# A fused Mamba and mixture-of-experts layer: the beginning put in another order

**Trace summary.** The page is one execution under the profiler, slowest core; times in us unless marked ns, Lnnn a source line. Parts: engine busy times, 40 slices in busy tenths (PEclk is TensorE's granted clock), DMA queues, the critical chain, the costliest instruction groups (busy, mean ns, idle before and its releaser), DMA issues.

```text
span 2714.3 us, 29033 instructions; the slowest of 8 cores (2698.0 to 2714.3 us)
## 1 busy us (share of the span) xinstructions
PE 1569.8 (58%) x7628; PEld 766.2 (28%) x7736; DVE 1909.0 (70%) x1490; ACT 1585.5 (58%) x2921; POOL 320.7 (12%) x290
## 2 busy tenths in 40 slices
PE   2625344543465545445645565556777777569995
PEld 1202111111132211112321232224444445326662
DVE  1197999997567999985789999979999941020003
ACT  4545666553468766546776676587777644234443
POOL 0000000000000000000007201001333203212220
PEclk9857577766787877767777788878998889689998
DMA  8399575777553443582211323242555487589975
GB/s 172 88 171 151 79 110 90 102 116 165 144 149 82 102 112 89 114 187 94 71 50 29 113 90 114 72 133 88 186 186 200 165 282 208 176 291 301 307 254 200
DMA packets 83695, 396.10 MB, mean 146 GB/s; under 512 B 21420, under 2 KB 30252, under 8 KB 55240
## 3 DMA queue, kind: packets, MB, share of 16 engines
q0 software_dynamic: 24544, 171.11, 30.0%
q1 hardware_dynamic: 58984, 223.05, 25.8%
HBM read 424.62 MB, written 123.64 MB: 202 GB/s over the span
## 4 chain that ended last, share of the span: by engine, by line
issue 35%; PE 22%; DMA 17%; DVE 15%; ACT 9%; POOL 1%; DVEq 1%; ACTq 0%; SPq 0%; POOLq 0%
PE ps_y L1564 6%; DVE abv L1100 6%; DVE hv L1089 4%; PE ps_c L1608 4%; PE ps_f L1479 4%; DMA xt<-x 3%; PE ps_a L1591 3%; DMA scr_y<-ysc,sinfo 3%; DMA bcrep<-scr_bc 3%; ACT abv L1374 2%; DMA wr<-scr_out 2%; DMA scr_x<-xt 2%; PE ps_f L1516 2%; DMA abv<-scr_y 1%; PE ps_f L1493 1%
## 5 line engine op out<-in xcount | busy, mean ns | idle before, releaser
L1089 DVE TENSOR_TENSOR_SCAN hv<-abv 128x2056 f16<-128x2056 f16 x256 | 1136.6, 4440 | 89.6 <-ACT abv L1374 71.4
L1374 ACT ACTIVATE abv<-ds,kc 128x512 f16<-128x512 f16 x1024 | 654.4, 710 | 72.8 <-DVE hv L1089 54.7
L1564 PE MATMUL ps_y<-abv,km 128*128 128x512 f16 x1024 | 356.1, 483 | 501.7 <-DVE abv L1100 500.1
L1079 DVE TENSOR_TENSOR abv<-ds,bcrep 128x2048 f16<-128x2048 f16 x256 | 309.2, 1208 | 51.6 <-PE ps_y L1564 27.3
L1100 DVE TENSOR_TENSOR abv<-hv,bcrep 128x2048 f16<-128x2048 f16 x256 | 312.1, 1219 | 6.4 <-DMA bcrep<-scr_bc 6.4
L1479 PE MATMUL ps_f<-xlnT,wr 128*128 128x512 bf16 x857 | 252.0, 448 | 80.2 <-ACT zr L1261 58.0
L1564 PEld LDWEIGHTS ps_y<-abv,km 128*128 128x128 f16 x1024 | 103.2, 111 | 684.4 <-issue 639.9
L986 DVE BATCH_NORM_STATS2 bst<-ps_f 128x6 f32<-128x512 f32 x11 | 7.7, 698 | 351.8 <-PE ps_f L1633 351.8
L1608 PE MATMUL ps_c<-wa,hT 128*128 128x512 bf16 x709 | 192.2, 424 | 45.8 <-ACT ysc L1352 25.4
L1340 ACT ACTIVATE hT<-ps_a,b 128x256 bf16<-128x256 f32 x304 | 126.2, 469 | 134.0 <-PE ps_a L1591 129.6
L1561 PE MATMUL ps_y<-xr,dd 128*128 128x512 f16 x64 | 32.7, 510 | 253.8 <-DVE zr L1107 253.8
(11 more groups left out here) (199 smaller groups left out, 2030.3 us busy)
## 6 DMA issues: line engine op xcount, KB each, us to landing
scr_e<-e_w POOLq DMA_DIRECT2D x30, 2048.0 KB, 19.9
wa<-scr_e POOLq DMA_DIRECT2D x56, 1024.0 KB, 6.4
wr<-scr_in SPq DMA_DIRECT2D x24, 1024.0 KB, 8.2
bcrep<-scr_e SPq DMA_DIRECT2D x24, 1024.0 KB
wa<-scr_e SPq DMA_DIRECT2D x20, 1024.0 KB
xt<-x SPq DMA_DIRECT2D x32, 512.0 KB, 5.7
bcrep<-scr_bc SPq DMA_DIRECT2D x32, 512.0 KB, 12.0
wr<-scr_out SPq DMA_DIRECT2D x14, 1024.0 KB, 7.8
```

Of the source, the lines that this page charges most:

```text
L1079: v.tensor_mul(bv[:, step % 2, :, 2:T + 2], wdt[:, s_ % 2, :].unsqueeze(1).broadcast_to((128, 4, T)), brep[:, 4 * j:4 * j + 4, :]).then_in ...
L1089: v.tensor_tensor_scan(hv[:].rearrange("p n t -> p (n t)"), av[:, step % 2].rearrange("p n t -> p (n t)"), bv[:, step % 2].rearrange("p n ...
L1374: inst = s.activation(av[:, step % 2, n, 2:T + 2], dtv[:, s_ % 2, :], ACT.Exp, scale=k_a[:, g, 4 * j + n:4 * j + n + 1])
L1564: inst = t.matmul(YB[:], k_eyh, bv[:, step % 2, n, 2:T + 2], start=False, stop=(j == 3 and n == 3))
```

**Timings so far.**

| | before |
|---|---|
| median of 3 runs, us | 2727.54 (2721.61 to 2768.41) |
| profiled execution, time / span, us | 2716.03 / 2714.3 |
| span of the 8 cores, us | 2698.0 to 2714.3 |
| mean granted TensorE clock of the 8 cores | 0.795 to 0.800 |
| VectorE / TensorE / ScalarE busy, share of the span | 70% / 58% / 58% |
| 0 to 17 us: DMA busy, data moved | 0.85, 154 GB/s |
| 17 to 55 us: DMA busy, data moved | 0.98, 195 GB/s |
| 133 to 147 us: DMA busy, data moved | 1.03, 286 GB/s |
| 1900 to 2714 us: TensorE busy, granted clock | 616.13 us, 0.89 |

**Task.**

```python
# attention part: a Mamba block on layernorm(x)
xz = jnp.einsum('bld,de->ble', x, in_proj_w); x_, z = jnp.split(xz, 2, axis=-1)
xc = conv1d(x_, conv_w, 4 taps, causal, per channel) + conv_b
x_ = jax.nn.silu(xc)
bcd = jnp.einsum('ble,ep->blp', x_, x_proj_w)       # 16 of B, 16 of C, 1 of dt
dt = jax.nn.softplus(bcd[..., -1:] * dt_w + dt_b)
h_t = exp(dt_t * A) * h_{t-1} + dt_t * x_t * B_t;  y_t = sum_n h_t * C_t
y = (y + x_ * D) * jax.nn.silu(z)
out = jnp.einsum('ble,ed->bld', y, out_proj_w)
# the layer
x = x + layernorm(mamba(layernorm(x)))
x = x + layernorm(moe(layernorm(x)))   # one shared and 15 routed experts, top 3
```

**Change tried.** Six things change in the first 150 us. The constants are loaded ahead of the rows. Blocks 2 and 3 of the first quarter get room of their own in `ds`, which is used for something else later, so all four blocks are loaded at once. GpSimd waits for all four blocks before it issues the second weight load. The activation of x, four calls after the projection loop, is put inside it, one call each time four groups are done, and the xproj matmuls wait for the activations piece by piece. The dt row of xproj is evicted and stored ahead of B and C. The activation of the first z groups moves from step -1 to step 1, behind the first two steps' exponentials.

```diff
-    for b in range(4):
-        p.put(p.act, -1, "silux", 0, b)
+            if g % 4 == 0:
+                p.put(p.act, -1, "silux", 0, g // 4 - 1)
...
-    p.put(p.act, -1, "siluz", 0, 0)
+    p.put(p.act, 1, "siluz", 0, 0)
...
+        def xrow(n):
+            if 2 <= n < 4:
+                return ds[:, (n - 2) * D:(n - 1) * D]
+            return xt[:, n % 2, :]
...
                 sy.wait_ge(a_bc, q + 1)
+                sy.dma_start(scr_dt[q:q + 1, :], bcd[32:33, :]).then_inc(d_bcs, 16)
                 sy.wait_ge(a_fev, od.f[("xproj", q)] + 1)
                 sy.dma_start(scr_bc[q], bch[:]).then_inc(d_bcs, 16)
-                sy.dma_start(scr_dt[q:q + 1, :], bcd[32:33, :]).then_inc(d_bcs, 16)
                 sy.wait_ge(d_bcs, 32 * (q + 1))
...
+            sy.dma_start(kc[:], pk_c).then_inc(d_c, 16)
             load_xt(0)
             load_xt(1)
-            sy.dma_start(kc[:], pk_c).then_inc(d_c, 16)
             sy.dma_start(km[:], pk_m).then_inc(d_m, 16)
+            for n in range(2, 4):
+                sy.dma_start(xrow(n), x_in[n * 128:(n + 1) * 128, :]).then_inc(d_wo3[n - 2], 16)
             sy.dma_start(k_fst, pk_f).then_inc(d_f, 16)
-            load_xt(2)
-            load_xt(3)
-            sy.dma_start(bcs, e_b2).then_inc(d_f, 16)
+            sy.dma_start(bcs, e_b2).then_inc(d_b1, 16)
...
             for mg in range(4):
+                if mg == 1:
+                    for n in range(2):
+                        g.wait_ge(d_xt[n], 16)
+                        g.wait_ge(d_wo3[n], 16)
                 g.dma_start(w_first[:, mg, :], w_in[mg]).then_inc(d_wx[mg], 16)
...
-                s.copy(bch[:], fbk(("xproj", q))[0:32, :]).then_inc(a_bc, 1)
-                s.copy(bcd[32:33, :], fbk(("xproj", q))[32:33, :]).then_inc(a_fev, 1)
+                s.copy(bcd[32:33, :], fbk(("xproj", q))[32:33, :]).then_inc(a_bc, 1)
+                s.copy(bch[:], fbk(("xproj", q))[0:32, :]).then_inc(a_fev, 1)
...
-                t.wait_ge(a_sx, 4 * q + 4)
                 if q == 0:
                     t.wait_ge(k_cpy, 1)
                 for g in range(NG):
+                    if g % 4 == 0:
+                        t.wait_ge(a_sx, 4 * q + g // 4 + 1)
                     inst = t.matmul(ps[0:33, :], k_xp[:, g, :], xr[:, xs(q, g), :], start=(g == 0), stop=(g == NG - 1))
```

More of the change, by code:

```diff
@@ L599, in load_xt @@
                 kind, a, b = od.xt[n]
-                if n >= 2:
+                if n >= 4:
                     pk, pa, pb = od.xt[n - 2]
@@ L774, in sp_prog @@
                 load_c(0, j)
-            sy.wait_ge(d_f, 32)
+            sy.wait_ge(d_f, 16)
             for h in range(2):
@@ L1052, in diags @@
             def diags():
-                v.wait_ge(d_f, 32)
+                v.wait_ge(d_f, 16)
                 v.wait_ge(d_m, 16)
@@ L1167, in norm1, with wait_xt @@
                 wait_xl(l_n)
-                s.wait_ge(d_xt[x_n % 2], 16 * (x_n // 2 + 1))
-                stats(xt[:, x_n % 2, :], mv, xl[:, l_n % 2, :])
-                s.activation(xl[:, l_n % 2, :], xt[:, x_n % 2, :], ACT.Identity,
+                wait_xt(x_n)
+                stats(xrow(x_n), mv, xl[:, l_n % 2, :])
+                s.activation(xl[:, l_n % 2, :], xrow(x_n), ACT.Identity,
                              scale=mv[:, 3:4], bias=mv[:, 2:3]).then_inc(a_n1, 1)
+            def wait_xt(x_n):
+                if 2 <= x_n < 4:
+                    s.wait_ge(d_wo3[x_n - 2], 16)
+                else:
+                    s.wait_ge(d_xt[x_n % 2], 16 * (1 if x_n < 2 else x_n // 2))
             def wait_xl(l_n):
@@ L1335, in relu @@
                 if i == 0 and c == 0:
-                    s.wait_ge(d_b1, 16)
+                    s.wait_ge(d_b1, 32)
                 s.wait_ge(p_w1, 4 * i + c + 1)
@@ L1379, in consts @@
                 s.activation(k_a, k_a, ACT.Exp).then_inc(k_rdy, 1)
-                s.wait_ge(d_f, 32)
+                s.wait_ge(d_f, 16)
+                s.wait_ge(d_b1, 32)
                 s.copy(k_b2[:], bcs)
@@ L1509, in op @@
                     for u in range(2):
-                        t.wait_ge(d_wo3[u], 16)
+                        t.wait_ge(d_wo3[u], 32)
                     w = [w_o3[:, u, :].rearrange("p (g n) -> p g n", g=8) for u in range(2)]
```

**Outcome.** New time over old: 0.9909, so faster.

| | before | changed |
|---|---|---|
| median of 4 runs each, us | 2724.57 | 2694.63 |
| profiled execution, time / span, us | 2716.03 / 2714.3 | 2700.72 / 2699.2 |
| span of the 8 cores, us | 2698.0 to 2714.3 | 2666.0 to 2699.2 |

The ratio is 0.9909 with a 95% interval of 0.9883 to 0.9935, that is 24.8 us less (17.7 to 31.9) of 2724.57. A second measurement on one chip gave 0.9916 (0.9885 to 0.9946), 22.9 us less. The ratios, and the means over executions given further down, leave out executions in which the cores of one die ran at a lower clock than the others, and of the one trace taken in such an execution (the kernel whose weight loads are not held back) only the four cores of the other die are read; so a ratio and the medians beside it need not agree exactly.

A forecast was written before the change was run, and what follows sets the result against it. Bound by one chain of loads, ScalarE and TensorE until the first scan, then by VectorE's scans. Gains of 14 + 6.5 + 2 = 22.5 us off 2727.5 gave 2705 us, range 2686 to 2726.

The forecast's parts named there:

- the beginning is one chain and its gain shifts everything behind it: Until the first scan: one chain through loads, ScalarE and TensorE, then VectorE's 256 scans; an early gain shifts everything behind.
- the sum: Whole kernel: 14 us from loads, 6.5 from projection and xproj, 2 from the z activation, 22.5 us gained.
- The loads: Before the first projection matmul: ScalarE starts at 10 us, four blocks at 7.5 us end near 41.5, 14 us gained.
- no weight load becomes late through the hold: Weight loads beside the projection: none was expected to become late; no size given.
- The loop: Projection loop: three activations overrun ScalarE's 1.34 us holes by 0.5 us each, with the table load 2.8 us.
- The end of the projection: Behind the projection loop: 6.8 us less activations and table load, about 2.5 us from xproj overlapping the last eviction and activation.
- Loop and end together: Projection loop and xproj behind it: the loop's overrun set against the shorter end, 6.5 us gained.
- The z activation behind the first exponentials: Before the first exponentials: the 1.91 us z activation leaves their path, 2 us gained.
- the two extra table loads cost nothing: Behind the first exponentials: 4.5 us against a 2.19 us hole delays later exponentials 2.3 us, with several microseconds to spare.

**Why the prediction was right.**

The forecast was 22.5 us less, and 24.8 were measured (ratio 0.9909, interval 0.9883 to 0.9935). The main cause is that the first scan starts 20.1 us earlier (114.9 instead of 135.0 on the mean of the cores), and that nothing behind it takes this back: in two traces from one chip the lead was 21.1 us at the first scan and 24.8 at the end. The larger part comes from the loads: with the loads changed alone the first scan came 13.9 us earlier and the mean span of the 8 cores was 13.3 us shorter (two standard errors 2.1), with the order of the work changed alone it was 7.1 and 7.1.

- That the beginning is one chain and its gain shifts everything behind it: right, by these leads. The forecast lies inside both measured intervals of the time saved, 17.7 to 31.9 and, in the second measurement, 14.7 to 31.3 us. Before the first scan, where it can be checked term by term, 20.1 and 21.1 us were measured in two traces, so the sum was 1.4 to 2.4 us too high there, by terms that err both ways.
- The loads, forecast 14 us, measured 14.3 at the first projection matmul (55.1 to 40.8): right in size, but by two errors that cancel, which is luck. ScalarE began at 6.6 us on the mean, not at 10. The wait for the 128 KB identity matrix that the transpositions need was left out of the sum: it lands at 16.5 on the mean, and on the slowest core ScalarE stood idle for 4.12 us in front of the first copy instead of 1.25, 2.87 us more. (Ten and four blocks of 7.5 make 40 and not the 41.5 of the prediction; the table load of 1.28 us would fill most of the gap, but the text does not say so.) The gain is made of two parts. The identity lands 7.4 us earlier (23.9 to 16.5), and the rows of blocks three and four are no longer waited for: from the first transposition to the projection it takes 24.3 us instead of 31.2. The first part hangs on holding back the second to fourth weight load until the rows are in: without this hold, on the mean of cores 0 to 3, the identity came at 24.0 us, the projection at 48.3, the first scan at 124.7, and the time was 7.9 us under that of before. The constants ahead of the rows and the room for four blocks were not run by themselves.
- That no weight load becomes late through the hold: right. In the changed kernel TensorE waited for no transfer on any core from the first projection matmul to the end of xproj, only for ScalarE.
- The loop, forecast 2.8 us longer: mis-sized, it got 6.2 and 5.2 longer in two traces (in the first, two cores had a granted clock of 0.81). Three activations cost 0.8 us each where 0.5 was forecast (a group takes 3.78 us instead of 2.99). The first of them also loads a table, 1.28 us, and the forecast counted only that: it makes TensorE stand for 2.31 us, and the eight matmuls behind the hole took 3.44 us instead of 1.89, at a granted clock of 0.79 over the 8 us around them. With the table loaded ahead of the loop the hole was 1.03 us, the clock stayed at 1.00 and the loop took 51.9 us, 2.3 more than before, with the three activations still in it.
- The end of the projection, forecast 9.3 us shorter (6.8 of activations and table load, 2.5 of overlap), measured 11.1 (15.1 to 4.0). Most of the rest is the clock. In the kernel before, the sixteen matmuls of xproj came behind an idle time of 9.65 us and took 5.16 us on the slowest core (5.46 on the mean); in the changed kernel they came behind almost none and took 2.77 + 1.02 us, at a granted clock of 1.00. That is 1.4 to 1.7 us that were not in the sum. On the slowest core of the kernel before the clock was 0.57 over the idle time and 0.73 over the stretch of these matmuls (the granted clock is the third number from the right):

```profile
107.00:115.00 8.00, 0.00 (x0) 0.00 (x0) 0.00 (x0) 7.86 (x5) 0.00 (x0) 0.57 0.00 0
115.00:121.00 6.00, 5.88 (x20) 2.31 (x21) 0.00 (x0) 0.60 (x2) 0.00 (x0) 0.73 0.00 0
```

- Loop and end together: forecast 6.5 us gained, measured 4.9 in the first trace and 5.9 in the second.
- The z activation behind the first exponentials, forecast 2 us, measured 1.0 and 0.8. The step that failed: the exponentials no longer wait for the activation, but then for the dt row, which on the slowest core lands 1.12 us after ScalarE is free. In the kernel before, the row's load was issued at 123.23 and took 6.0 us, so it was there at about 129.2, and the exponentials began at 129.99: on that core about 0.8 us could be won (an estimate from these three numbers). That the two extra table loads cost nothing was right: the scan that follows them started without a wait.

**What to carry to other kernels.**

In a beginning that is one chain, list everything that the first instruction of every engine reads, the small constants too: here a 128 KB identity matrix, queued behind the first rows and beside weight loads, set the start of TensorE, and holding back the weight loads that are not needed until 13 us into the projection was worth 7.6 of the 14.3 us that the loads gained. Work put into the holes of a pipelined loop costs what it overruns plus what the stalled engine loses afterwards; a table load is better made where ScalarE waits anyway. Where a lead is in front of a long stage that one engine paces, measure it at that stage's start and at the end, because two end-to-end times 25 us apart say little on which of several changes made them; and where the metric is the slowest of 8 cores, look at their mean too, which spreads less from one execution to the next.

**What the runs showed of the hardware.**

- A table load in front of an activation took 1.28 us in every trace that was read. The Trainium skill (ScalarE: Activation LUTs, What ACT_TABLE_LOAD costs) gives 1283 ns for the load and 1380 ns more for a drain. The load agrees; of the drain this trace shows nothing: on core 2 of the changed kernel the eviction before it ends at 57.89 us, the load starts at 57.96 and the activation at 59.25.
- Two DMA queues with work shared the engines by packets and not by bytes or time: in the changed kernel without the hold, from 14 to 16 us on core 0, GpSimd's queue moved 43 packets of a converting weight load in 94.2% of the engines' time and SyncE's queue 41 packets in 12.2% of it; from 16 to 18 us it was 35 and 35 packets in 90.1% and 10.4%.
- In the first trace of the changed kernel two cores of one die, 0 and 1, had a granted clock of 0.81 in the loop from 46 us on, between the two levels, while cores 2 and 3 of that die had 1.00 in most of it. Core 0 and then core 3; each line has the stretch and its length, the busy time and count of TensorE, its weight loads, VectorE, ScalarE and GpSimd, then the granted clock, the DMA share and GB/s:

```profile
46.00:52.00 6.00, 5.90 (x23) 2.10 (x21) 1.81 (x10) 2.84 (x8) 0.00 (x0) 0.81 1.03 172
70.00:96.00 26.00, 24.15 (x89) 8.90 (x88) 3.40 (x20) 14.11 (x32) 0.00 (x0) 0.81 0.23 87
```

```profile
46.00:52.00 6.00, 5.53 (x26) 2.21 (x25) 1.81 (x10) 2.85 (x8) 0.00 (x0) 1.00 1.05 180
70.00:96.00 26.00, 22.23 (x98) 8.83 (x97) 2.71 (x15) 15.23 (x34) 0.00 (x0) 1.00 0.20 74
```

The loop took 58.3 and 58.2 us on cores 0 and 1 and 54.4 to 55.7 on the others, and no core of the kernel before ran below 1.00 there (61 to 97 us). The Trainium skill (TensorE: Matmul & The Clock Gate, Seeing it yourself) tells of a limiter that takes a whole die to 13/16; the value agrees with 0.81, the whole die doesn't: here two cores of four show it. In the second trace the mean loop was 1.0 us shorter. What sets it off here wasn't tried.
